# First setup of a cross-attention kernel: order of loads, copies, idle products and turns

## The edit

The value weights are loaded on SyncE's queue behind the key weights and ahead of the tokens (they were on ScalarE's queue). TensorE begins with nine products of a zeroed tile. VectorE copies the projected values, ScalarE the projected keys. The feature products move behind the folding. ScalarE copies the folded values of the first four heads, VectorE those of the other twelve, with token scalings from the tenth head on. The folded values are turned in front of the tokens.

```diff
--- before.py
+++ after.py
@@ -370,21 +370,22 @@
     with ExitStack() as stack:
         m = Memory(nc, stack, "a0s")
         NB, CH = 6, FEATURE_CHUNKS
-        FIRST_TILES, DVE_TILES = 8, 12
+        DVE_TILES, ACT_VALUES, FILL = 12, 4, 9
 
         wqT, wo = m.sb("wqT", [P, HEADS, D]), m.sb("wo", [P, HEADS, D])
         wk, wv = m.sb("wk", [P, 1024]), m.sb("wv", [P, 1024])
         kT, vT = m.sb("kT", [P, 8, CTX]), m.sb("vT", [P, 8, CTX])
         valueT = m.sb("valueT", [P, BATCH, PADDED_KEYS])
+        zeros = m.sb("zeros", [P, P])
         xn, moments = m.sb("xn", [P, TILES, D]), m.sb("moments", [P, TILES, 2])
         variance, rstd = m.sb("variance", [P, TILES]), m.sb("rstd", [P, TILES])
         minus_fm, first_exp = m.sb("minus_fm", [P, 8]), m.sb("first_exp", [P, 1])
         banks = [m.bank(f"b{i}") for i in range(NB)]
         turn_banks = [m.bank(f"xn_turned{i}") for i in range(2)]
-        x_loaded, k_loaded, v_loaded, fold_loaded, ident_loaded, eps_ready, half_ready, padded = (
-            m.sem(n) for n in ("x_loaded", "k_loaded", "v_loaded", "fold_loaded", "ident_loaded", "eps_ready", "half_ready", "padded"))
-        proj, kv_kept, folded, keys_kept, values_kept, turned, act_turned, dve_turned = (
-            m.sem(n) for n in ("proj", "kv_kept", "folded", "keys_kept", "values_kept", "turned", "act_turned", "dve_turned"))
+        x_loaded, k_loaded, v_loaded, fold_loaded, ident_loaded, eps_ready, half_ready, padded, zeroed = (
+            m.sem(n) for n in ("x_loaded", "k_loaded", "v_loaded", "fold_loaded", "ident_loaded", "eps_ready", "half_ready", "padded", "zeroed"))
+        proj, k_kept, v_kept, folded, keys_kept, act_values, dve_values, turned, act_turned, dve_turned = (
+            m.sem(n) for n in ("proj", "k_kept", "v_kept", "folded", "keys_kept", "act_values", "dve_values", "turned", "act_turned", "dve_turned"))
         stats_ready, moments_ready, variance_ready, rstd_ready, dve_scaled, pool_scaled, xn_turned, xn_kept = (
             m.sem(n) for n in ("stats_ready", "moments_ready", "variance_ready", "rstd_ready", "dve_scaled", "pool_scaled", "xn_turned", "xn_kept"))
         minus_ready, spread_ready, z_ready, features_ready = (m.sem(n) for n in ("minus_ready", "spread_ready", "z_ready", "features_ready"))
@@ -394,9 +395,17 @@
         def scale(op, t):
             return op(xn[:, t, :], x[:, t, :], moments[:, t, 0:1], rstd[:, t:t + 1], ALU.subtract, ALU.mult)
 
+        def value_kept(h):
+            return (act_values, h + 1) if h < ACT_VALUES else (dve_values, h - ACT_VALUES + 1)
+
+        def keep_value(copy, h):
+            n = 4 * (h // 2) + 2 + h % 2
+            return copy(valueT[:, :, place(h):place(h) + KEYS], banks[n % NB][:, 0:CTX].rearrange("p (b k) -> p b k", b=BATCH))
+
         @block.sync
         def _(sp):
             sp.dma_start(wk[:, :], io["Wk"]).then_inc(k_loaded, 16)
+            sp.dma_start(wv[:, :], io["Wv"]).then_inc(v_loaded, 16)
             sp.dma_start(x[:, :, :], io["x"]).then_inc(x_loaded, 16)
             for w, name in ((wqT, "WqT"), (wo, "Wo")):
                 for half in range(2):
@@ -407,6 +416,7 @@
 
         @block.gpsimd
         def _(pool):
+            nc.gpsimd.memset(zeros[:, :], 0.0).then_inc(zeroed, 1)
             nc.gpsimd.memset(eps[:, :], EPS).then_inc(eps_ready, 1)
             nc.gpsimd.memset(minus_half[:, :], -0.5).then_inc(half_ready, 1)
             pads = [t.rearrange("p (n c) -> p n c", c=HALF_PADDED)[:, :, HALF_KEYS:HALF_PADDED]
@@ -426,6 +436,9 @@
         @block.tensor
         def _(pe):
 
+            pe.wait_ge(zeroed, 1)
+            for i in range(FILL):
+                nc.tensor.matmul(turn_banks[0][:, 0:P], zeros[:, :], zeros[:, :], start=True, stop=True)
             for c in range(8):
                 for i, w in enumerate((wk, wv)):
                     n = 2 * c + i
@@ -433,43 +446,31 @@
                         pe.wait_ge((k_loaded, v_loaded)[i], 32 - 16 * i)
                     if n >= NB:
 
-                        pe.wait_ge(kv_kept, n - NB + 1)
+                        pe.wait_ge((k_kept, v_kept)[i], (n - NB) // 2 + 1)
                     nc.tensor.matmul(banks[n % NB][:, 0:CTX], w[:, P * c:P * c + P], ctxT[:, :], start=True, stop=True).then_inc(proj, 1)
-            pe.wait_ge(spread_ready, 1)
-            for ch in range(CH):
-                nc.tensor.matmul(turn_banks[ch][:, 0:CTX], layer1.spread[:, P * ch:P * ch + P], ctxT[:, :], start=True, stop=True).then_inc(z_ready, 1)
 
             pe.wait_ge(fold_loaded, 64)
+            pe.wait_ge(k_kept, 8)
+            pe.wait_ge(v_kept, 8)
             for c in range(HEADS // 2):
                 for i, (w, kv) in enumerate(((wqT, kT), (wo, vT))):
                     for odd in range(2):
                         n = 4 * c + 2 * i + odd
                         rows = slice(64 * odd, 64 * odd + 64)
-                        if n < 4:
-
-                            pe.wait_ge(kv_kept, 16 - 4 + n + 1)
                         if n >= NB:
                             if i == 0:
-                                pe.wait_ge(values_kept, 2 * (c - 2) + odd + 1)
+                                pe.wait_ge(*value_kept(2 * (c - 2) + odd))
                             else:
                                 pe.wait_ge(keys_kept, 2 * (c - 1) + odd + 1)
                         nc.tensor.matmul(banks[n % NB][:, 0:CTX], w[rows, 2 * c + odd, :], kv[rows, c, :], start=True, stop=True).then_inc(folded, 1)
+            pe.wait_ge(spread_ready, 1)
+            for ch in range(CH):
+                nc.tensor.matmul(turn_banks[ch][:, 0:CTX], layer1.spread[:, P * ch:P * ch + P], ctxT[:, :], start=True, stop=True).then_inc(z_ready, 1)
+
             pe.wait_ge(ident_loaded, 16)
-            pe.wait_ge(features_ready, CH)
-            for g in range(4):
-                if 4 * g < DVE_TILES:
-                    pe.wait_ge(dve_scaled, g + 1)
-                else:
-                    pe.wait_ge(pool_scaled, 1)
-                if g >= 2:
-
-                    pe.wait_ge(xn_kept, g - 1)
-                for i in range(4):
-                    last = nc.tensor.transpose(turn_banks[g % 2][:, P * i:P * i + P], xn[:, 4 * g + i, :], ident[:, :])
-                last.then_inc(xn_turned, 1)
-
             pe.wait_ge(padded, 1)
-            pe.wait_ge(values_kept, HEADS)
+            pe.wait_ge(act_values, ACT_VALUES)
+            pe.wait_ge(dve_values, HEADS - ACT_VALUES)
             pe.wait_ge(keys_kept, HEADS)
             for t in range(TURNS):
                 if t >= NB:
@@ -479,31 +480,52 @@
                     last = nc.tensor.transpose(banks[t % NB][:, P * i:P * i + P], valueT[:, b, P * c:P * c + P], ident[:, :])
                 last.then_inc(turned, 1)
 
+            pe.wait_ge(features_ready, CH)
+            for g in range(4):
+                if 4 * g < DVE_TILES:
+                    pe.wait_ge(dve_scaled, g + 1)
+                else:
+                    pe.wait_ge(pool_scaled, 1)
+                if g >= 2:
+
+                    pe.wait_ge(xn_kept, g - 1)
+                for i in range(4):
+                    last = nc.tensor.transpose(turn_banks[g % 2][:, P * i:P * i + P], xn[:, 4 * g + i, :], ident[:, :])
+                last.then_inc(xn_turned, 1)
+
         @block.scalar
         def _(act):
             act.dma_start(ctxT[:, :], io["ctxT"]).then_inc(k_loaded, 16)
-            act.dma_start(wv[:, :], io["Wv"]).then_inc(v_loaded, 16)
             early.load(act, ("features",))
             act.wait_ge(eps_ready, 1)
             nc.scalar.activation(first_exp[:, :], eps[:, :], ACT.Exp)
-            for n in range(16):
-                act.wait_ge(proj, n + 1)
-                nc.scalar.activation((kT, vT)[n % 2][:, n // 2, :], banks[n % NB][:, 0:CTX], ACT.Copy).then_inc(kv_kept, 1)
+            for c in range(8):
+                act.wait_ge(proj, 2 * c + 1)
+                nc.scalar.activation(kT[:, c, :], banks[2 * c % NB][:, 0:CTX], ACT.Copy).then_inc(k_kept, 1)
+            keys = keyT[:, :].rearrange("p (b h k) -> p b h k", b=BATCH, h=HEADS)
+
+            def act_copy(to, of):
+                return nc.scalar.activation(to, of, ACT.Copy)
+
+            for c in range(HEADS // 2):
+                for h in (2 * c, 2 * c + 1):
+                    n = 4 * c + h % 2
+                    act.wait_ge(folded, n + 1)
+                    nc.scalar.activation(keys[:, :, h, :], banks[n % NB][:, 0:CTX].rearrange("p (b k) -> p b k", b=BATCH), ACT.Copy,
+                                         scale=64 ** -0.5).then_inc(keys_kept, 1)
+                for h in (2 * c, 2 * c + 1):
+                    if h < ACT_VALUES:
+                        act.wait_ge(folded, 4 * c + 2 + h % 2 + 1)
+                        keep_value(act_copy, h).then_inc(act_values, 1)
             for ch in range(CH):
                 act.wait_ge(z_ready, ch + 1)
```

(51 more changed lines are left out.)

## What the kernel has to compute

```python
def _L0_xattn_ref(x, context, Wq, Wk, Wv, Wo):      # x normalised; context 4 x 77 rows of 128; 16 heads of 64
    q = (x @ Wq).reshape(B, L, H, DH).transpose(0, 2, 1, 3)
    k = (context @ Wk).reshape(B, R, H, DH).transpose(0, 2, 1, 3)
    v = (context @ Wv).reshape(B, R, H, DH).transpose(0, 2, 1, 3)
    scores = jnp.einsum('bhld,bhrd->bhlr', q, k) * SCALE
    attn = jax.nn.softmax(scores, axis=-1)
    out = jnp.einsum('bhlr,bhrd->bhld', attn, v)
    return out.transpose(0, 2, 1, 3).reshape(B, L, INNER) @ Wo

x = x + _L0_xattn_ref(_layernorm(x), ctx_1024, ...)
x = x + _L0_ffn_ref(_layernorm(x), ...)
x = x + _L1_xattn_ref(ctx_1024, ctx_1024, _layernorm(x), ...)
x = x + _L1_ffn_ref(_layernorm(x), ...)
```

## The kernel as it stood

| what | us |
|---|---|
| median of 3 runs (lowest, highest) | 837.9 (835.97, 840.17) |
| profiled execution: its own time | 836.48 |
| its span | 834.7 |
| TensorE busy in the span | 771.2 (92%) |
| VectorE busy | 679.2 (81%) |
| ScalarE busy | 462.8 (55%) |
| first 38 us: TensorE, VectorE, ScalarE busy | 28.71, 18.24, 20.79 |
| first product of attention starts at | 38.04 |

### Profiler output for the unedited kernel

How to read it: one execution, slowest core, us unless ns; L and a number is a source line. 1 busy time by engine, 2 the same in 40 slices (tenths; PEclk the granted TensorE clock), 3 DMA queues, 4 the chain that set the end, 5 groups by cost and what they waited for, 6 DMA issues and landing times. The chain is left out here.

```text
span 834.7 us, 13149 instructions
## 1 busy us (share of the span) xinstructions
PE 771.2 (92%) x4376; PEld 640.1 (77%) x4376; DVE 679.2 (81%) x1814; ACT 462.8 (55%) x1066; POOL 154.3 (18%) x168
## 2 busy tenths in 40 slices
PE   6989999799999999998789999549999999999997
PEld 4758788678898888897647888437888888888886
DVE  2788874688798797895458886768999999999997
ACT  4698864553443443440178883525666666666664
POOL 2166440320101101000015332001010110101010
PEclk9999999899999999998999999759999999999999
DMA  9100000255555456456000000126766767676662
GB/s 304 39 1 1 1 1 1 93 160 171 146 171 166 119 172 169 126 161 170 0 1 1 2 1 1 39 46 152 168 145 155 162 139 170 136 171 147 156 152 70
DMA packets 64724, 87.35 MB, mean 105 GB/s; under 512 B 38544, under 2 KB 48528, under 8 KB 58128
## 3 DMA queue, kind: packets, MB, share of 16 engines
q1 hardware_dynamic: 63648, 85.81, 39.7%
q10 hardware_dynamic: 1008, 0.70, 0.3%
HBM read 66.04 MB, written 20.45 MB: 104 GB/s over the span
## 5 line engine op out<-in xcount | busy, mean ns | idle before, releaser
L1289 ACT ACTIVATE f1e_gate<-f1e_g 128x512 f32<-128x512 f32 x132 | 78.8, 597 | 73.0 <-PE f1e_g L1217 72.1
L1348 DVE TENSOR_TENSOR f1e_hid_lo<-f1e_hid,f1e_hid_hi 128x512 fp32r<-128x512 f32 x132 | 101.2, 767 | 0.1
L1296 ACT ACTIVATE f1e_hid_hi<-f1e_hid 128x512 fp32r<-128x512 f32 x132 | 83.1, 629 | 25.8 <-DVE f1e_hid L1344 22.3
L1334 DVE TENSOR_TENSOR f1e_scaled<-f1e_gate,f1e_comb 128x512 f32<-128x512 f32 x128 | 88.6, 692 | 4.3 <-DMA f1e_comb<-comb_rows 3.7
L1344 DVE TENSOR_TENSOR f1e_hid<-f1e_scaled,f1e_u 128x512 f32<-128x512 f32 x128 | 88.0, 687 | 4.5
L1208 POOL TENSOR_TENSOR f1e_w_lo<-f1e_raw,f1e_w_hi 128x384 fp32r<-128x384 f32 x31 | 32.4, 1044 | 265.6 <-ACT f1e_w_hi L1279 265.6
L1023 DVE TENSOR_TENSOR f0t_mixed<-f0t_act_w,f0t_weight 128x512 f32<-128x512 f32 x64 | 42.5, 683 | 38.6 <-PE f0t_weight L816 38.4
L878 ACT ACTIVATE f0t_act_w<-f0t_feed 128x512 f32<-128x512 f32 x64 | 38.1, 597 | 63.1 <-PE f0t_feed L797 63.1
L816 PE MATMUL f0t_weight<-f0t_row_in,f0t_key_in 128*128 128x128 f32 x512 | 66.7, 280 | 4.2 <-DMA f0t_row_in<-slot_rows 4.2
L816 PEld LDWEIGHTS f0t_weight<-f0t_row_in,f0t_key_in 128*128 128x128 f32 x512 | 64.2, 196 | 7.6 <-DMA f0t_row_in<-slot_rows 5.8
L797 PE MATMUL f0t_feed<-main_xnT,early_downT 128*128 128x256 f32 x256 | 62.9, 395 | 3.7 <-ACT f0t_act_w L878 3.7
(11 more groups left out here) (219 smaller groups left out, 1728.6 us busy)
## 6 DMA issues: line engine op xcount, KB each, us to landing
f1e_comb<-comb_rows SPq DMA_DIRECT2D x64, 512.0 KB, 6.4
slot_keys<-f0t_key_out SPq DMA_DIRECT2D x16, 1024.0 KB, 3.9
f1e_raw<-in_pairs SPq DMA_DIRECT2D x32, 192.0 KB, 6.3
slot_rows<-f0t_row_out SPq DMA_DIRECT2D x16, 128.0 KB, 3.7
f0t_row_in<-slot_rows SPq DMA_DIRECT2D x128, 16.0 KB, 3.5
main_x<-in_x SPq DMA_DIRECT2D x1, 1024.0 KB, 7.5
early_downT<-in_downT SPq DMA_DIRECT2D x1, 1024.0 KB, 8.0
early_up<-in_up SPq DMA_DIRECT2D x1, 1024.0 KB, 9.5
```

The lines of the kernel that those rows point to most:

```text
L1289: nc.scalar.activation(gate[:, n % 2, :], g_bank[n % 2][:, :], ACT.Silu).then_inc(silu_ready, 1)
L1296: nc.scalar.activation(hid_hi[:, n % RING, :], hid[:, n % RING, :], ACT.Copy).then_inc(hi_ready, 1)
L1334: nc.vector.tensor_tensor(scaled[:, n % 2, :], gate[:, n % 2, :], comb[:, pair % 2, 512 * g:512 * g + 512], ALU.mult).then_inc(scaled_read ...
L1348: nc.vector.tensor_tensor(hid_lo[:, n % RING, :], hid[:, n % RING, :], hid_hi[:, n % RING, :].bitcast(F32), ALU.subtract).then_inc(lo_read ...
```

## Timing with the edit

The kernel now needs 0.55% more time.

The kernel after took 842.85 us (median of 10 runs, 839.32 to 845.05) beside 837.92 us before (10 runs, 834.90 to 840.17). The ratio is 1.0055, 95% interval 1.0036 to 1.0075: slower by about half a per cent. In a later set of runs the same kernel took 843.59 us, ratio 1.0075 (1.0056 to 1.0093).

A forecast was written before the change was run, and what follows sets the result against it. The prediction took the end of the setup, at a barrier before attention, as the bound. Its chain of steps ended at 34.4 instead of 37.45 us, saving about 3 us: 834.8 us, range 832.3 to 838.2.

The forecast's parts named there:

- Value weights, short products: Setup, SyncE queue and TensorE: weights land near 6.7 us, not 9.04; projection products run at the short duration, 0.68 us for two.
- Projections done at 14.6: Setup, TensorE: 15 products of about 0.52 us end near 14.6 us, five us earlier than before.
- VectorE's chain: Setup: statistics near 15.0 us after eight value copies, statistics and aggregates end at 19.4, GpSimd's power 2.9, scaling near 22.9.
- last value: Setup, VectorE: six value copies and seven scalings from 22.9 us, last value kept near 27.1, where it was 30.4.
- value turns done: Setup: ten groups of value turns take 4.5 us and end near 31.6.
- token turns copied: Setup, ScalarE: four token turns copied alone after the value turns, 2.2 us plus 0.6 of start, to 34.4.
- The way to a slower kernel that was named: Setup: feature tables still land at 11.7 us, value copies start at 12.4, TensorE idles three us; kernel ends near 839.
- the remaining 797 us taken as fixed: Behind the setup's barrier: the change acts only in the first 37.5 us, so only that end matters.

## Review

### Why the prediction missed

The forecast was 834.8 us, in the range 832.3 to 838.2, with a chance of 0.06 for slower by over half a per cent. The change made it slower by 0.55% (842.85 us beside 837.92).

**Value weights, short products: right.** The weights were expected near 6.7 us and came at 6.59. Pairs of projection products took 0.79 and 0.68 us from the start, against 1.39 before.

**Projections done at 14.6: wrong, 17.1.** The forecast let VectorE copy values as soon as they were there, and held that its first work, the feature tables, would come early since half a megabyte of weights left their queue. They came at 10.94 us, against 11.68 before. TensorE found no free bank and stood idle for 2.2 us. The Trainium skill, "Trainium Kernel Development and Optimization", section "Key Constraints", says that DMAs issued by several engines run on the same 16 DMA engines and interleave, so that another queue saves issue time only. The trace agrees: with the half megabyte on another queue the first table's transfer was issued 0.5 us sooner (at 1.17 in place of 1.66 us), and the tables were there 0.7 us sooner.

**VectorE's chain: durations right, start wrong.** Statistics of 3.2 us, aggregates of 1.2 and a power of 2.93 on GpSimd were as forecast. But the statistics began at 17.52 instead of 15.0, and everything behind them kept that lag: scaling from 25.4 (22.9 forecast), last value 29.5 (27.1), value turns done at 34.3 (31.6), token turns copied at 37.3 (34.4). Of 3 us saved in the setup 0.2 were left. The run with the value copies put ahead of the feature tables shows the size of this step: projections done at 14.7 and attention 1.9 us sooner than before.

**The way to a slower kernel that was named.** The forecast put up a late feature table as the strongest way to a slower kernel, ending near 839. It was named and then held unlikely. It happened in the setup almost as told, with 2.2 us of idle TensorE, and in another execution with 3.05 us and the long products behind them. It explains a time equal to before, not the loss of 5 us.

**The step that failed: the remaining 797 us taken as fixed.** The forecast carried the setup's saving to the end of the program one for one. Unchanged stages got 6.5 us longer in the profiled execution: 1.7 in attention, 3.6 in the product-key stage (where each tile's chosen slots are stored and loaded again), 1.2 behind. The forecast had no term for this. Even with all 3 us of the setup won, these 6.5 would have made it 841.3.

**The main cause.** The loss comes with the nine idle products at TensorE's front, in this order of the setup. Taking them alone out of the kernel brought 842.85 us to 837.79, the time of before (ratio 0.9994, interval 0.9974 to 1.0014), while attention started at 37.9 us in place of 37.8. They bought nothing, since VectorE's chain sets the end of the setup. They have no fixed price: added to the kernel before they made it 839.63 us (ratio 1.0017, 0.9995 to 1.0040), and with VectorE's value copies moved ahead of the feature tables and the idle products kept it took 838.76 (1.0007, 0.9986 to 1.0028). The 5 us need the idle products and the value copies behind the tables together.

**How they cost, first part: the place in the program.** The idle products move every later instruction of TensorE by 36. With 36 instructions that do no array work in place of them, the kernel took 839.77 us, ratio to before 1.0029 (1.0007 to 1.0050). This is 2 of the 5 us by the medians, 2.9 of 5.1 by the ratios; it is clear of before, and only just clear of the kernel without them. What the move changes can be seen. TensorE's instructions are fetched in packets of 16 KB, and a packet now lies beside the stores of the sixth tile's slots, where store to load takes 5.3 us in place of 4.1. TensorE waits 6.8 us for rows in the product-key stage, against 3.8 without the 36 instructions. But the kernel before has such long ways at two other tiles (5.26 and 5.60 us), and their sum over the stage is the same (65.3 us before, 65.2 here). So it isn't more delay of the stores. That the fetches delay the stores is read from their coincidence: none was moved alone. And why the same delay at other tiles makes TensorE wait longer wasn't tested.

**Second part: the clock.** Over all executions the mean granted clock was 0.967 without the idle products and 0.963 with them, and the difference is clear of its spread. The clock has two levels, so this is 55.7 us at the lower one against 62.6 (twice the missing share of the span). A pair of products takes twice as long there (1.39 us against 0.68), so the 6.9 us more are worth at most some 3.5 us, an estimate from these numbers. With the idle products behind the projections the mean was 0.966, and with the 36 inert instructions 0.965. So the lower clock comes mainly with idle products ahead of the projections. The two parts aren't separate: the clock also fell during the wait of 5.59 us for rows.

The Trainium skill, "Runtime: NRT & Kernel Launch", section "Instruction fetch mechanics", says that an engine refills its instructions in 16 KiB blocks of 256 by its own DMA queue, and that the cost of a boundary is "mostly hidden". The trace agrees on the blocks (35 packets, 0.57 MB, so 16 KB each), and all 35 together took 0.3% of the DMA engines' time. The run with 36 inert instructions shows that where the boundaries lie can be worth some 0.3% of a kernel.

**What stays open.** Why the idle products cost 5 us with the value copies behind the tables, some 1.5 in the kernel before and next to nothing with the value copies first (838.76 with, 838.50 without them). One candidate is TensorE's clock at its lower level from 13.0 to 16.5 us, behind an idle time of 3.05 us in the setup, which in one execution moved attention's start to 40.1; another is the low stretch from 49.0 to 55.8 in attention, a stage that took 1.7 us longer with it. But with TensorE's idle time in the setup filled by nine more idle products neither appeared in the profiled execution, attention took 108.6 us as before, and the kernel took 844.15 us. With the idle products behind the projections it took 841.31, so their place ahead of them makes some 1.5 us of it. And with the value copies first, 1.1 us of setup won without any idle product were lost elsewhere (838.50 against 837.9). What decides there wasn't found. Low stretches of the clock lie differently in every profiled execution: the first behind the setup at 150.7 us before, at 47.7 without the idle products, at 49.0 and 54.0 in two executions of after. The Trainium skill, "TensorE: Matmul & The Clock Gate", section "HAM oscillation — how this bites in real kernels", describes a clock that falls where the array pauses and must be won back. The traces agree in kind: the products behind a wait of 5.59 us for rows took 3.78 us where 2.05 is the other level. But the idle time of 2.18 us in the setup of after was followed by no fall. No run here could set where it falls.

### What to carry to other kernels

Idle products at the front are worth having only where the next wait of the chain is TensorE's own: here the end of the setup followed from VectorE's statistics and GpSimd's power, and without the idle products it came at the same time (37.9 against 37.8 us). Before an operation is put behind a small table on the same engine, read when that table lands now (11.68 us here), and take that as its time, whatever else leaves its queue. In this kernel, with 92% of TensorE busy, 36 instructions in front moved the total by some 0.3%, nearly as much as the 0.4% that the whole change was forecast to gain. To tell an edit's own effect from that of its place, measure the same kernel with inert instructions in its place. And before two traces are compared, see where each one's time lies among the executions of its kernel: the four short stages here all came from short executions.

### What the runs showed of the hardware

- Where instructions stand in the program counts: 36 satisfied instructions at TensorE's front took the kernel from 0.9994 (0.9974 to 1.0014) to 1.0029 (1.0007 to 1.0050) of before. They moved the long ways from a tile's store to its load (4.8 to 5.7 us, the shortest are 3.8) from the tenth and fifteenth tiles to the sixth and eleventh, and 72 instructions moved them to the seventh. At the sixth tile the record of the 128 KB store took 2.09 us to issue with the fetch beside it, in place of 0.34; before, it took 2.10 at the tenth.
- TensorE's last waits for rows in the product-key stage were 2.87 and 0.57 us before and 0.61 and 5.59 after, with the same work around them, and in both a tile's 16 products ran at half clock behind the longer of the two.
- Nine idle products of a zeroed tile, 4.0 us at the very start, went with a lower mean granted clock over the whole 840 us: 0.963 against 0.967. With the value copies first the two were 0.964 and 0.965, not clear of noise.
- One program in two executions had TensorE idle for 2.18 and for 3.05 us at the same place. Behind the shorter the products kept 0.68 us a pair, behind the longer they took 1.23, and attention started at 37.8 and at 40.1 us.
